# A graph network layer on one core: one product, one small vector operation and one gather put elsewhere in each engine's step

## Chip, cores and metric

The kernel runs on 1 core of one Trainium2 chip. The metric is the device time of one execution in microseconds (us). Before the change the median of 3 runs is 3450.36 us (3434.79 to 3455.89).

## What is computed

A layer of a graph network on 50,000 nodes of 256 numbers and 75,000 edges (sorted by their row node), followed by a residual sum and a second norm. Cut to what matters:

```python
h = jnp.concatenate([x[row], x[col]], axis=-1)
msgs = jax.nn.silu(h @ W1.T + b1) @ W2.T + b2
agg = jax.ops.segment_sum(msgs, row, num_segments=n_nodes)
cnt = jax.ops.segment_sum(jnp.ones((row.shape[0], 1), x.dtype), row, num_segments=n_nodes)
agg = agg / (cnt + 1e-08)
gi = agg @ w_ih.T + b_ih
gh = x @ w_hh.T + b_hh
r = jax.nn.sigmoid(i_r + h_r); z = jax.nn.sigmoid(i_z + h_z); n = jnp.tanh(i_n + r * h_n)
x_new = (1.0 - z) * n + z * x
x = _layernorm(x + (gamma * (x_new - mu) / jnp.sqrt(var + 1e-05) + beta))
```

## The kernel before

A first part (up to about 970 us) multiplies all nodes by the two halves of W1, writes the products to memory (xa_rows for the row node, xb_rows for the other), and sorts the edges into a table. The change does not touch it.

The second part is a software pipeline over 391 tiles of 128 nodes. Each tile has two rounds of up to 128 edges (FAST = 2). Each engine has its own list of stages with an offset: in step c the engine does the stages in the order of the list, each for tile c + offset. The function run writes this order out: some steps ahead, a loop of 63 rounds over six steps each (XS = 6), and the last steps. Engines are tied by semaphores alone. What an engine does within a step is strictly in the order of its list.

What matters here for one tile:
- GpSimd (POOL), **gather** (L1278): two indirect DMAs, one for each round of edges, fetch rows of xb_rows into the tile got, which has three buffers. **message_low** (L1291) subtracts the rounded message from the full one, 128x512, as soon as ScalarE's second silu (L1041) is there. **arguments** and **roots** (L1306, L1311) give 1/sqrt of the variances. **differ** (L1285) subtracts the candidate state from x and waits for ScalarE's cand (L1072). **fetch_slot** (L1270) copies the indices of three tiles, in every third step.
- VectorE (DVE), in the order of its list: mean_low, shift_row, residual_stats, **gated_difference** (L1149, needs differ), residual_moments, **select** (L1128, two operations on 16-bit numbers that build the one-hot selection), **new_state** (L1155), x_low, state_stats, norm_gamma, state_moments, **reset_gate** (L1136, tile u_sb), **candidate_input** (L1143, tile cand_in), **number** and **inverse** (L1172, L1176, the count of a tile's edges and its reciprocal), **add_destinations** (L1120, tile pre), add_beta, residual (L1202).
- ScalarE (ACT): after the gates it has **candidate** (L1072, tile cand) and behind it **scale_sum** (L1079, tile mean), which waits for inverse.
- TensorE (PE): **transpose_mean** (L989), hidden_gates and input_gates (L932, the large products), **sum_high** (L976) and **sum_low** (L981), which add the messages of a tile up in bank 3 and whose end number waits for, **spread_first** and **spread_second** (L966 and L967, each twice: the row node's part for the edges of the next tile, into bank 2), hidden_candidate, transposes (L919, L921). Sum_low waits for message_low, spread_second's end is what add_destinations waits for.
- SyncE issues the loads of x (four tiles ahead, once the difference and x + beta of six tiles before are done), of part, and the stores.

Of the kernel before, what the change touches and what calls it, by code (L numbers as in the profile page):

```python
# [36 lines left out]
NT = -(-N // P)  # L37
# [7 lines left out]
FAST = 2  # L45
# [22 lines left out]
def build(nc, x, src, dst, W1, b1, W2, b2, w_ih, w_hh, b_ih, b_hh, gamma, beta, out):  # L68
    ctx = ExitStack()
    with ctx:  # L70
# [86 lines left out]
        with ExitStack() as tmp:  # L157
            def tb(name, shape, dt):
                return tmp.enter_context(nc.sbuf_tensor("sb_" + name, shape, dt))
# [17 lines left out]
            with nc.Block() as block:  # L177
# [60 lines left out]
                @block.tensor  # L238
                def _(pe):
                    pe.wait_ge(const_made, 2)  # L240
                    for n, (loaded, _, _, blocks) in enumerate(banks_of):
                        pe.wait_ge(loaded, 16)
                        for b, (raw, o, col) in enumerate(blocks):
                            last = nc.tensor.transpose(banks[n][:, b * P:(b + 1) * P], raw[:, o, col:col + P], ident[:, :])
                        last.then_inc(w_transposed, 1)

                @block.scalar
                def _(act):
                    act.wait_ge(rows_ready, 2)
                    nc.scalar.activation(c_high[:, :], c_row[:, :], ACT.Copy).then_inc(rows_high, 1)  # L250
                    for n, (_, target, col, _) in enumerate(banks_of):
                        act.wait_ge(w_transposed, n + 1)
                        if target is None:
                            nc.scalar.activation(flat(wih_t)[:, col:col + 512], banks[n][:, :], ACT.Copy)
                        else:
                            nc.scalar.activation(flat(target[0])[:, col:col + 512], banks[n][:, :], ACT.Copy).then_inc(w_high, 1)
# [57 lines left out]
        with ExitStack() as tmp:  # L314
# [14 lines left out]
            rows = tb("rows", [P, 2, MT, D], F32)  # L329
# [323 lines left out]
        with ExitStack() as tmp:  # L653
# [171 lines left out]
            def run(eng, stages, lo, hi):  # L825
                def step(u, c):
                    for off, stage in stages:
                        if c + off >= 0 and (c >= LO and not isinstance(u, int) or c + off < NT):
                            stage(u, c + off)
                for c in range(lo, LO):  # L830
                    step(0, c)
                with eng.Fori(0, LOOPS) as u:
                    for c in range(LO, LO + XS):
                        step(u, c)
                for c in range(HI, hi):
                    step(0, c)
# [36 lines left out]
            with nc.Block() as block:  # L873
# [36 lines left out]
                def _(pe):  # L910
# [99 lines left out]

                    pe.wait_ge(rows_placed, 96)
                    with pe.If(rounds["PE"] <= FAST):
                        run(pe, ((-1, transpose_mean), (0, hidden_gates), (-1, input_gates), (0, sum_high), (1, spread_first), (0, sum_low), (1, spread_second),
                                 (0, hidden_candidate), (2, transposes)), -2, NT + 1)
                    with pe.Else():
                        in_turn(pe, (transposes, spread_first, spread_second, hidden_gates, sum_high, sum_low, further,
# [86 lines left out]
                def _(dve):  # L1103
# [145 lines left out]
                    with dve.If(rounds["DVE"] <= FAST):  # L1249
                        run(dve, ((-1, mean_low), (-5, shift_row), (-4, residual_stats), (-4, residual_stats_there),  # L1250
                                  (-2, gated_difference), (-4, residual_moments), (2, select), (-2, new_state), (1, x_low),
                                  (-2, state_stats), (-2, state_stats_there), (-3, norm_gamma), (-2, state_moments),
                                  (-1, reset_gate), (-1, candidate_input), (0, number), (0, inverse),
                                  (1, add_destinations), (-1, add_beta), (-3, residual)), -2, NT + 5)
                    with dve.Else():
                        in_turn(dve, (select, x_low, add_destinations, further, number, inverse, mean_low, reset_gate,
# [6 lines left out]
                def _(pool):  # L1263
# [9 lines left out]

                        pool.wait_ge(S["slot_ready"], group_there(u, c))

                    def gather(u, c):
                        for r in range(FAST):
                            pool.indirect_dma_start(got[:, c % 3, r * D:(r + 1) * D], None, xb_rows,  # L1278
                                                    bass.IndirectOffsetOnAxis(ap=slot[:, (c // GROUP) % 2, r, c % GROUP:c % GROUP + 1], axis=0)).then_inc(gathered[c % 3], 16)

                    def differ(u, c):
                        pool.wait_ge(S["cand_done"], XS * u + (c + 1))
                        if c >= 2:
                            pool.wait_ge(S["zd_done"], XS * u + (c - 1))
                        nc.gpsimd.tensor_tensor(diff[:, c % 2, :], xs[:, c % XS, :], cand[:, c % 2, :], ALU.subtract).then_inc(S["diff_done"], 1)  # L1285
# [64 lines left out]
                        nc.gpsimd.tensor_tensor(m_low[:, :], m_msg[:, :], m_high[:, 0:D].bitcast(F32), ALU.subtract).then_inc(S["m_low_done"], 1)  # L1350

                    with pool.If(rounds["POOL"] <= FAST):
                        run(pool, ((2, gather), (0, message_low), (3, slot_there), (-2, arguments), (-4, last_arguments),
                                   (-2, roots), (-4, last_roots), (-1, differ), (4, fetch_slot)), -4, NT + 5)
                    with pool.Else():
                        in_turn(pool, (fetch_slot, slot_there, apart, gather, message_low, further, differ,
                                       state_argument, state_root, residual_argument, residual_root), further)
# [23 lines left out]
```

## Time and profile before

| | before |
|---|---|
| median of 3 runs | 3450.36 us |
| the profiled execution, its span | 3457.28 us, 3455.6 us |
| PE busy, and weight loads | 3354.5 us (97%), 2985.8 us (86%) |
| DVE, ACT, POOL busy | 3040.9 (88%), 2368.5 (69%), 2579.8 us (75%) |
| mean granted TensorE clock | 0.995 |
| message_low, 391 times | 510.0 us, 1304 ns each |
| indirect gathers, 782 times | 789.0 us, 1009 ns each |
| DMA, mean over the span | 150 GB/s |

Busy is the time in which an engine had an instruction in work; matmuls overlap, so a busy PE need not be PE at its peak. "PEld" are the weight loads, which run beside the products. In a timeline a row gives the start in us, the length in us, the engine, the line, the operation, the tiles it writes and reads, how many equal ones are merged (x2: the length is that of all of them together) and, in square brackets, how long the engine had been idle before it and what ended that.

### The profile page before, as it was taken

What the parts mean: (1) busy time and instruction counts of PE and PEld (TensorE: products, weight loads), DVE (VectorE), ACT (ScalarE), POOL (GpSimd) and SP (SyncE); (2) the same over time, 40 slices, a digit from 0 to 9 for tenths busy, and PEclk for the clock granted to TensorE, in tenths of its full rate; (3) what the DMA queues carried; (4) which work ended last, traced back from release to release, by engine and by line L of the source; (5) the groups of instructions that cost most, each with busy time, mean ns of one, the idle gap of its engine ahead of it and who ended that gap; (6) DMA issues with size and microseconds to landing.
All of it is one profiled execution on the core that took longest, in us unless ns stands there. A gap on an engine that the chain in (4) does not pass through costs nothing.

```text
span 3455.6 us, 90153 instructions
## 1 busy us (share of the span) xinstructions
PE 3354.5 (97%) x22746; PEld 2985.8 (86%) x22747; DVE 3040.9 (88%) x10198; ACT 2368.5 (69%) x5982; POOL 2579.8 (75%) x3189
## 2 busy tenths in 40 slices
PE   6999999999899999999999999999999999999998
PEld 5888888888688888888888888888888888888887
DVE  5888888888589989999999999998999999999998
ACT  4666666666477777777777777777777777777776
POOL 3666666666577778777777877877787777877876
PEclk9999999999899999999999999999999999999999
DMA  5666666666434334443434334443443444443432
GB/s 168 240 237 240 234 237 238 243 233 235 165 119 124 121 118 127 121 125 118 124 121 124 122 120 124 124 124 120 126 124 121 121 125 124 122 124 121 126 120 89
DMA packets 271310, 517.69 MB, mean 150 GB/s; under 512 B 55334, under 2 KB 157766, under 8 KB 258856
## 3 DMA queue, kind: packets, MB, share of 16 engines
q1 hardware_dynamic: 214984, 414.38, 36.4%
q0 software_dynamic: 56288, 102.89, 10.0%
q8 instruction: 14, 0.23, 0.0%
q14 instruction: 24, 0.20, 0.0%
HBM read 311.44 MB, written 205.62 MB: 150 GB/s over the span
## 4 chain that ended last, share of the span: by engine, by line
PE 64%; DVE 4%; issue 2%; ACT 1%; POOL 1%; DMA 0%; SPq 0%; ACTq 0%; DVEq 0%; POOLq 0%
PE bank L932 43%; PE bank L989 5%; PE bank L981 2%; PE bank L967 2%; PE bank L966 2%; PE bank L976 2%; PE bank L995 2%; PE bank L919 2%; DVE sb_sel L1128 2%; PE bank L998 1%; PE bank L921 1%; ACT sb_mh L1025 1%; DVE sb_stats L1160 0%; ACT sb_mean L1079 0%; DVE sb_cand_in L1143 0%
## 5 line engine op out<-in xcount | busy, mean ns | idle before, releaser
L1278 POOL DMA_INDIRECT sb_got<-xb_rows,sb_slot x782 | 789.0, 1009 | 195.2 <-issue 192.2
L630 POOL DMA_INDIRECT edge_table<-sb_pay,sb_index x586 | 574.8, 981 | 196.4 <-issue 187.3
L932 PE MATMUL bank<-sb_whh,sb_xh 128*128 128x512 f32 (+1 forms) x3128 | 711.6, 350 | 0.0
L932 PE MATMUL bank<-sb_wc,sb_mh 128*128 128x512 f32 (+1 forms) x3128 | 682.1, 340 | 0.0
L932 PEld LDWEIGHTS bank<-sb_wc,sb_mh 128*128 128x128 f32 x3128 | 507.4, 188 | 88.8
L1291 POOL TENSOR_TENSOR sb_msg_l<-sb_msg,sb_msg_h 128x512 fp32r<-128x512 f32 x391 | 510.0, 1304 | 25.8 <-ACT sb_msg L1041 12.9
L932 PEld LDWEIGHTS bank<-sb_whh,sb_xh 128*128 128x128 f32 x3128 | 479.4, 189 | 41.3 <-issue 5.1
L1072 ACT ACTIVATE sb_cand<-sb_cand_in 128x256 f32<-128x256 f32 x391 | 163.5, 418 | 379.2 <-DVE sb_cand_in L1143 379.2
L932 PE MATMUL bank<-sb_wc,sb_ml 128*128 128x512 f32 (+1 forms) x1564 | 401.8, 338 | 0.0
L932 PE MATMUL bank<-sb_whh,sb_xl 128*128 128x512 f32 (+1 forms) x1564 | 400.6, 337 | 0.0
L1285 POOL TENSOR_TENSOR sb_diff<-sb_xs,sb_cand 128x256 f32<-128x256 f32 x391 | 286.1, 732 | 125.2 <-ACT sb_cand L1072 125.2
L1025 ACT ACTIVATE sb_mh<-bank 128x384 fp32r<-128x384 f32 x391 | 192.2, 491 | 260.7 <-PE bank L989 260.7
L1311 POOL TENSOR_TENSOR sb_rstd<-sb_arg,sb_columns 128x2 f32<-128x2 f32 (+1 forms) x393 | 284.6, 724 | 30.8
L548 DVE CUSTOM_DVE_ANT_0 sb_scratch<-bank,sb_onehot 128x392 f16<-128x392 f32 x586 | 304.8, 557 | 0.0
L932 PEld LDWEIGHTS bank<-sb_wc,sb_ml 128*128 128x128 f32 x1564 | 266.9, 188 | 36.5
L408 PE MATMUL bank<-sb_w1b,sb_xt_high 128*128 128x256 f32 x1564 | 297.9, 313 | 0.4 <-DVE sb_xt_low L555 0.4
L494 ACT ACTIVATE sb_rows<-bank 128x256 f32<-128x256 f32 x391 | 150.3, 384 | 212.7 <-PE bank L408 212.6
L932 PEld LDWEIGHTS bank<-sb_whh,sb_xl 128*128 128x128 f32 x1564 | 266.6, 188 | 33.5
L1106 DVE TENSOR_TENSOR sb_ml<-bank,sb_mh 128x256 fp32r<-128x256 f32 x391 | 166.2, 425 | 141.1 <-ACT sb_mh L1025 141.1
L1120 DVE TENSOR_TENSOR sb_pre<-bank,sb_got 128x512 f32<-128x512 f32 x391 | 270.4, 692 | 4.7 <-PE bank L967 3.3
L561 DVE TENSOR_TENSOR sb_parts<-bank,sb_parts 128x256 fp32r<-128x256 f32 x391 | 165.9, 424 | 115.1 <-ACT sb_parts L501 106.2
L1038 ACT ACTIVATE sb_msg_h<-sb_pre 128x512 fp32r<-128x512 f32 x391 | 252.5, 646 | 0.0
(148 smaller groups left out, 9432.0 us busy)
## 6 DMA issues: line engine op xcount, KB each, us to landing
sb_part<-xa_rows SPq DMA_DIRECT2D x390, 256.0 KB, 3.1
xa_rows<-sb_parts SPq DMA_DIRECT2D x97, 1024.0 KB
sb_xs<-in_x_dram SPq DMA_DIRECT2D x390, 128.0 KB, 2.0
out_dram<-sb_out_sb SPq DMA_DIRECT2D x390, 128.0 KB, 2.4
sb_x<-in_x_dram SPq DMA_DIRECT2D x97, 512.0 KB
xb_rows<-sb_rows SPq DMA_DIRECT2D x97, 512.0 KB, 2.7
sb_got<-xb_rows,sb_slot POOLq DMA_INDIRECT x782, 3.5
edge_table<-sb_pay,sb_index POOLq DMA_INDIRECT x586
```

The costliest lines, as they stand in the source:

```text
L408: last = nc.tensor.matmul(row_bank[q % 2][:, 0:D], xt[:, q % 2, d, :], w[:, d, :], start=False, stop=(n == 5), skip_group_check=True)
L548: nc.vector.tensor_tensor_reduce(out=scratch[:, half, :], in0=rank_bank[half][:, 0:NW], in1=onehot[:, q, half, :], scale=1.0, scalar=0.0, ...
L630: pool.indirect_dma_start(table, bass.IndirectOffsetOnAxis(ap=index[:, c % 2, n:n + 1], axis=0), pay[:, c % 2, n:n + 1], None, bounds_chec ...
L932: mm = nc.tensor.matmul(bank, left(k), right[:, k, a:z], start=first and n == 0, stop=last and n == 5, skip_group_check=put)
L989: last = nc.tensor.transpose(b_mean[:, k * P:(k + 1) * P], mean[:, c % 2, k * P:(k + 1) * P], ident[:, :])
L1025: nc.scalar.activation(mh[:, c % 2, :], b_mean[:, 0:3 * P], ACT.Copy).then_inc(S["mh_done"], 1)
L1038: nc.scalar.activation(msg_h[:, c % 2, :, 0:D], rows_of_pre, ACT.Silu).then_inc(S["silu_h_done"], 1)
L1120: nc.vector.tensor_tensor(pre[:, c % 2, :], b_pre[:, :], got[:, c % 3, :], ALU.add).then_inc(S["pre_ready"], 1)
L1278: pool.indirect_dma_start(got[:, c % 3, r * D:(r + 1) * D], None, xb_rows, bass.IndirectOffsetOnAxis(ap=slot[:, (c // GROUP) % 2, r, c % G ...
L1285: nc.gpsimd.tensor_tensor(diff[:, c % 2, :], xs[:, c % XS, :], cand[:, c % 2, :], ALU.subtract).then_inc(S["diff_done"], 1)
L1291: nc.gpsimd.tensor_tensor(msg_l[:, c % 2, :, :], msg[:, :, :], msg_h[:, c % 2, :, 0:D].bitcast(F32), ALU.subtract).then_inc(S["msg_l_done" ...
L1311: nc.gpsimd.tensor_tensor(rstd[:, c % 3, k], arg[:, c % 3, k], columns[:, 0:2][:, k], ALU.pow).then_inc(S["rstd_done"], 1)
```

## The change

TensorE's list has sum_low directly behind sum_high, ahead of both spreads. VectorE's list has number ahead of candidate_input. GpSimd's gather is split: the first of a tile's two gathers is issued ahead of the difference for the tile three on, the second stays at the head of the next step, for the same tile, which is then two on. Nothing is added or removed; the second list (in_turn), for tiles with more edges, still issues both together and is not run on these inputs.

```diff
--- before.py
+++ after.py
@@ -1010,7 +1010,7 @@
 
                     pe.wait_ge(rows_placed, 96)
                     with pe.If(rounds["PE"] <= FAST):
-                        run(pe, ((-1, transpose_mean), (0, hidden_gates), (-1, input_gates), (0, sum_high), (1, spread_first), (0, sum_low), (1, spread_second),
+                        run(pe, ((-1, transpose_mean), (0, hidden_gates), (-1, input_gates), (0, sum_high), (0, sum_low), (1, spread_first), (1, spread_second),
                                  (0, hidden_candidate), (2, transposes)), -2, NT + 1)
                     with pe.Else():
                         in_turn(pe, (transposes, spread_first, spread_second, hidden_gates, sum_high, sum_low, further,
@@ -1250,7 +1250,7 @@
                         run(dve, ((-1, mean_low), (-5, shift_row), (-4, residual_stats), (-4, residual_stats_there),
                                   (-2, gated_difference), (-4, residual_moments), (2, select), (-2, new_state), (1, x_low),
                                   (-2, state_stats), (-2, state_stats_there), (-3, norm_gamma), (-2, state_moments),
-                                  (-1, reset_gate), (-1, candidate_input), (0, number), (0, inverse),
+                                  (-1, reset_gate), (0, number), (-1, candidate_input), (0, inverse),
                                   (1, add_destinations), (-1, add_beta), (-3, residual)), -2, NT + 5)
                     with dve.Else():
                         in_turn(dve, (select, x_low, add_destinations, further, number, inverse, mean_low, reset_gate,
@@ -1273,10 +1273,16 @@
 
                         pool.wait_ge(S["slot_ready"], group_there(u, c))
 
-                    def gather(u, c):
-                        for r in range(FAST):
+                    def gather(u, c, rows=range(FAST)):
+                        for r in rows:
                             pool.indirect_dma_start(got[:, c % 3, r * D:(r + 1) * D], None, xb_rows,
                                                     bass.IndirectOffsetOnAxis(ap=slot[:, (c // GROUP) % 2, r, c % GROUP:c % GROUP + 1], axis=0)).then_inc(gathered[c % 3], 16)
+
+                    def gather_first(u, c):
+                        gather(u, c, (0,))
+
+                    def gather_second(u, c):
+                        gather(u, c, (1,))
 
                     def differ(u, c):
                         pool.wait_ge(S["cand_done"], XS * u + (c + 1))
@@ -1350,8 +1356,8 @@
                         nc.gpsimd.tensor_tensor(m_low[:, :], m_msg[:, :], m_high[:, 0:D].bitcast(F32), ALU.subtract).then_inc(S["m_low_done"], 1)
 
                     with pool.If(rounds["POOL"] <= FAST):
-                        run(pool, ((2, gather), (0, message_low), (3, slot_there), (-2, arguments), (-4, last_arguments),
-                                   (-2, roots), (-4, last_roots), (-1, differ), (4, fetch_slot)), -4, NT + 5)
+                        run(pool, ((2, gather_second), (0, message_low), (3, slot_there), (-2, arguments), (-4, last_arguments),
+                                   (-2, roots), (-4, last_roots), (3, gather_first), (-1, differ), (4, fetch_slot)), -4, NT + 5)
                     with pool.Else():
                         in_turn(pool, (fetch_slot, slot_there, apart, gather, message_low, further, differ,
                                        state_argument, state_root, residual_argument, residual_root), further)
```

TensorE within one step of the loop, before and then after. bank3 is the sum of the messages, bank2 the spread.

```order
L976 MATMUL bank3<-sb_msg_h,sb_sel 128x258 x2
L966 MATMUL bank2<-sb_part,sb_sel_t 128x256
L967 MATMUL bank2<-sb_part,sb_sel_t 128x256
L981 MATMUL bank3<-sb_msg_l,sb_sel 128x256 x2
L966 MATMUL bank2<-sb_part,sb_sel_t 128x256
```

```order
L932 MATMUL bank4<-sb_wc0,sb_ml 128x256 x2
L976 MATMUL bank3<-sb_msg_h,sb_sel 128x258 x2
L981 MATMUL bank3<-sb_msg_l,sb_sel 128x256 x2
L966 MATMUL bank2<-sb_part,sb_sel_t 128x256
L967 MATMUL bank2<-sb_part,sb_sel_t 128x256
L966 MATMUL bank2<-sb_part,sb_sel_t 128x256
```

The pair L981 moved ahead of two spread products.

VectorE, the end of a step in the loop, with what each row waits for, before and then after. sb_inv from a bank is number, sb_inv from sb_inv is inverse.

```order
L1143 SCALAR_TENSOR_TENSOR sb_cand_in<-sb_u_sb,bank 128x256 [waits cand_done,u_done]
L1172 TENSOR_SCALAR sb_inv<-bank 128x1 [waits sum_done]
L1175 REGISTER_ALU
L1176 RECIPROCAL sb_inv<-sb_inv 128x1 [waits inv_done]
L1120 TENSOR_TENSOR sb_pre<-bank,sb_got 128x512 [waits silu_f_done,gathered1,pre_done]
```

```order
L1172 TENSOR_SCALAR sb_inv<-bank 128x1 [waits sum_done]
L1143 SCALAR_TENSOR_TENSOR sb_cand_in<-sb_u_sb,bank 128x256 [waits cand_done,u_done]
L1175 REGISTER_ALU
L1176 RECIPROCAL sb_inv<-sb_inv 128x1 [waits inv_done]
L1120 TENSOR_TENSOR sb_pre<-bank,sb_got 128x512 [waits silu_f_done,gathered1,pre_done]
```

Number, with its wait for the sum, now stands between reset_gate and candidate_input.

GpSimd, from a step's slot copy to the next step's difference, before and then after (six lines were added above, so L1285, L1291, L1306 and L1311 are L1291, L1297, L1312 and L1317 after).

```order
L1270 COPY sb_slot<-sb_slots 128x12
L1278 DMA sb_got<-xb_rows,sb_slot 128x256 x2
L1288 REGISTER_ALU
L1291 TENSOR_TENSOR sb_msg_l<-sb_msg,sb_msg_h 128x512 [waits sum_done,silu_f_done]
L1274 REGISTER_ALU
L1306 TENSOR_TENSOR sb_arg<-sb_mv,sb_columns 128x2 [waits mv2_done,mv_done,slot_ready]
L1311 TENSOR_TENSOR sb_rstd<-sb_arg,sb_columns 128x2 [waits arg_done]
L1285 TENSOR_TENSOR sb_diff<-sb_xs,sb_cand 128x256 [waits zd_done,cand_done]
```

```order
L1278 DMA sb_got<-xb_rows,sb_slot 128x256
L1297 TENSOR_TENSOR sb_msg_l<-sb_msg,sb_msg_h 128x512 [waits sum_done,silu_f_done]
L1312 TENSOR_TENSOR sb_arg<-sb_mv,sb_columns 128x2 [waits mv2_done,mv_done,slot_ready]
L1317 TENSOR_TENSOR sb_rstd<-sb_arg,sb_columns 128x2 [waits arg_done]
L1278 DMA sb_got<-xb_rows,sb_slot 128x256
L1291 TENSOR_TENSOR sb_diff<-sb_xs,sb_cand 128x256 [waits zd_done,cand_done]
L1270 ISA [waits pre_ready,sel16_ready]
L1270 COPY sb_slot<-sb_slots 128x12
L1278 DMA sb_got<-xb_rows,sb_slot 128x256
```

One DMA stands ahead of message_low now, the other between the roots and the difference.

## Rows read from the trace of the kernel before

**Rows 1.** Busy us (instructions) of PE, PEld, DVE, ACT, POOL; clock, DMA; main loop.
```profile
1100.00:3400.00 2300.00, 2270.02 (x14717) 2023.84 (x14715) 2093.86 (x6822) 1676.78 (x3949) 1818.75 (x2275) 1.00 0.40 123
```

**Rows 2.** Waits over the whole trace: total us, how many, longest.
```profile
ACT sb_sel L1060 <- DVE sb_sel L1128: 39.2, 34, 2.2
...
PEld bank L989 <- ACT sb_mean L1079: 34.6, 34, 1.1
```

**Rows 3.** Timeline (start, length, engine) of a plain step, from one mean transpose to the next.
```profile
2205.33 0.31 PEld L989 LDWEIGHTS bank<-sb_ident,sb_mean 128*128 128x128 f32 x3
...
2209.87 0.42 DVE L1136 SCALAR_TENSOR_TENSOR sb_u_sb<-sb_trz,bank 128x256 f32<-128x256 f32 x1
...
2210.08 0.40 PE L981 MATMUL bank<-sb_msg_l,sb_sel 128*128 128x256 f32 x2
...
2210.33 0.42 DVE L1143 SCALAR_TENSOR_TENSOR sb_cand_in<-sb_u_sb,bank 128x256 f32<-128x256 f32 x1
...
2210.66 0.15 DVE L1172 TENSOR_SCALAR sb_inv<-bank 128x1 f32<-128x1 f32 x1
2210.78 0.42 ACT L1072 ACTIVATE sb_cand<-sb_cand_in 128x256 f32<-128x256 f32 x1 [0.98 <-DVE sb_cand_in L1143]
2210.85 0.17 DVE L1176 RECIPROCAL sb_inv<-sb_inv 128x1 f32<-128x1 f32 x1
...
2210.96 0.69 DVE L1120 TENSOR_TENSOR sb_pre<-bank,sb_got 128x512 f32<-128x512 f32 x1
...
2211.11 0.46 ACT L1079 ACTIVATE sb_mean<-bank,sb_inv 128x258 f32<-128x258 f32 x1
...
2211.48 0.28 PE L921 MATMUL bank<-sb_ident,sb_sel 128*128 128x128 f16 x2
...
2211.61 0.31 PEld L989 LDWEIGHTS bank<-sb_ident,sb_mean 128*128 128x128 f32 x3
```

**Rows 4.** Timeline, TensorE, where the mean was ready early.
```profile
2347.48 0.28 PE L921 MATMUL bank<-sb_ident,sb_sel 128*128 128x128 f16 x2
...
2347.59 0.50 PE L989 MATMUL bank<-sb_ident,sb_mean 128*128 128x128 f32 x3
```

**Rows 5.** Timeline, VectorE and GpSimd, in a step with a long select.
```profile
2245.12 0.95 POOL L1278 DMA_INDIRECT sb_got<-xb_rows,sb_slot  x1 [0.31 <-issue]
...
2245.59 1.76 DVE L1128 TENSOR_SCALAR sb_sel<-sb_lane,sb_slot 128x128 f16<-128x128 f16 x2
...
2246.10 1.20 POOL L1291 TENSOR_TENSOR sb_msg_l<-sb_msg,sb_msg_h 128x512 fp32r<-128x512 f32 x1
```

**Rows 6.** Timeline, the same place of a plain step, with the difference's consumer L1149.
```profile
2207.35 0.96 POOL L1278 DMA_INDIRECT sb_got<-xb_rows,sb_slot  x1 [0.30 <-issue]
2207.36 0.45 DVE L1149 SCALAR_TENSOR_TENSOR sb_zd<-sb_trz,sb_diff 128x256 f32<-128x256 f32 x1
...
2208.12 0.41 DVE L1155 SCALAR_TENSOR_TENSOR sb_xn<-sb_zd,sb_cand 128x256 f32<-128x256 f32 x1
...
2208.34 1.26 POOL L1291 TENSOR_TENSOR sb_msg_l<-sb_msg,sb_msg_h 128x512 fp32r<-128x512 f32 x1
```

**Rows 7.** Timeline of a step in which the gathers had ended sooner.
```profile
3402.01 0.96 POOL L1278 DMA_INDIRECT sb_got<-xb_rows,sb_slot  x1 [0.30 <-issue]
...
3402.94 0.38 DVE L1128 TENSOR_SCALAR sb_sel<-sb_lane,sb_slot 128x128 f16<-128x128 f16 x2
...
3403.23 1.48 POOL L1291 TENSOR_TENSOR sb_msg_l<-sb_msg,sb_msg_h 128x512 fp32r<-128x512 f32 x1 [0.26 <-ACT sb_msg L1041]
3403.24 0.42 DVE L1155 SCALAR_TENSOR_TENSOR sb_xn<-sb_zd,sb_cand 128x256 f32<-128x256 f32 x1
```

**Rows 8.** Timeline, GpSimd, another step of that kind.
```profile
1487.72 1.49 POOL L1291 TENSOR_TENSOR sb_msg_l<-sb_msg,sb_msg_h 128x512 fp32r<-128x512 f32 x1
```

**Rows 9.** Timeline, GpSimd, roots and difference of a plain step.
```profile
2210.22 0.73 POOL L1311 TENSOR_TENSOR sb_rstd<-sb_arg,sb_columns 128x2 f32<-128x2 f32 x1
2211.28 0.73 POOL L1285 TENSOR_TENSOR sb_diff<-sb_xs,sb_cand 128x256 f32<-128x256 f32 x1 [0.33 <-ACT sb_cand L1072]
```

## The prediction, made before the run

> **What bounds the kernel now.** I read the busy time by stretch first, then the waits, then the timeline of single steps. From 1100 to 3400 us, inside the loop over the 391 tiles, TensorE is busy for 2270 of 2300 us [rows 1]. At most 30 us of idle time are left there for anyone to win. The list of waits says where TensorE stops: at the transposes of the mean, L989, 34 times, 34.6 us in all. Nearly the same number of times, 34, and 39.2 us in all, ScalarE waits for VectorE's select, L1128 [rows 2]. These are the same steps, and they are the only stall of size.
>
> A plain step shows a second, thin bound. ScalarE's mean ends at 2211.11 + 0.46 = 2211.57 and the weight load of the transposes starts at 2211.61, so it starts when the mean is handed over [rows 3]. From the selection's transposes (L921) to those of the mean it is 2211.48 to about 2211.62, 0.14 us; where the mean was ready early it is 2347.48 to 2347.59, 0.11 us [rows 3, 4]. So TensorE waits about 0.03 us in every plain step, and the chain of one step, 2211.61 − 2205.33 = 6.28 us [rows 3], runs u_sb, cand_in, cand, mean, transposes. **Whatever delays cand_in delays the whole loop**, by its full length.
>
> The long stall has its cause in GpSimd. In a bad step the second gather ends at 2245.12 + 0.95 = 2246.07, message_low starts at 2246.10, and the selects, started at 2245.59, last 1.76 us instead of 0.38 [rows 7]: they end at 2247.35, message_low at 2246.10 + 1.20 = 2247.30 [rows 5]. In a plain step the same gather ends at 2208.31 and message_low starts at 2208.34, again directly behind it, and nothing is held up [rows 6]. The two engines thus compete for access at a point where a few hundredths of a microsecond decide, and VectorE loses in about 32 of 391 steps.
>
> **The change part by part.**
>
> *GpSimd: one gather leaves the head of the step.* Before message_low stand then 0.96 us of gather instead of two (with the 0.30 us between them). The roots end at 2210.22 + 0.73 = 2210.95 [rows 9]. With the issue gap of 0.30 [rows 6] the first gather runs to about 2212.3, and the difference, which had started at 2211.28 [rows 9], runs from 2212.3 to 2213.0, 1 us later. Its consumer on VectorE, L1149, stands at 2207.36 + 6.28 = 2213.64 [rows 3, 6]: 0.6 us are left, so this costs nothing. Without that cover every microsecond of lateness would be VectorE's. Behind the difference stand fetch_slot (needed two steps later), and on SyncE's queue the load of x four tiles ahead, which has more than a step in hand. The second gather then runs from 2213.3 to 2214.3. Message_low can't start before ScalarE's silu hands over; in the step of rows 7 its gather ended at 3402.97 and it waited 0.26 us for silu, to 3403.23. Its start lay 0.01 us ahead of new_state's [rows 7]; in the frame of the plain step that is 2208.12 + 6.28 = 2214.39 [rows 3, 6], and the gather ends just ahead of it.
>
> So the layout after is that of rows 7 and 8: the gather has ended, message_low asks at the start of new_state (3403.23 against 3403.24) and gives way: it lasts 1.48 us and 1.49 us [rows 7, 8] instead of 1.26 [rows 6], the selects last 0.38 and new_state 0.42 [rows 7]. It still ends where it did: 3404.71 is 1.47 us behind new_state's start, as 2209.60 is 1.48 us behind that of the plain step. I take it that the bad step goes: **−39 us** [rows 2]. Bounds: −39 (all go) and 0 (all stay); a new loss is a rival below.
>
> *TensorE: sum_low ahead of the four spread products.* Nothing is added. L981's pair moves up by two products, 2210.08 to 2209.84 (0.12 us each), and ends at 2210.24. Message_low's end, 2209.60 [rows 6], still lies ahead of its weight load at about 2209.73, by 0.13 us. The spread products end where they did. Cost **0**; if message_low were later by more than that, TensorE would stand still for the excess.
>
> *VectorE: number ahead of candidate_input.* The count is ready at 2210.24 + 0.04 (hand-over, as mean to load) = 2210.28. VectorE could take it at 2209.87 + 0.33 = 2210.20, the spacing of cand_in and inv [rows 3]. So it starts at 2210.28. The next instruction follows such a one-column operation at 0.11 us (reciprocal 2210.85, pre 2210.96), so cand_in starts at about 2210.39 instead of 2210.33. That is +0.06 us on the thin chain, and the mean does not profit from the earlier inverse: mean starts 0.33 us behind cand, while the reciprocal had ended 0.09 us before, at 2211.02 [rows 3]. Bounds: 0 (if number fits into the gap between u_sb and cand_in) and 0.12 (if a whole operation and its wait are added). I take 0.05 on average, since the step at the loop's branch has slack of its own: 391 × 0.05 = **+20 us**. Add_destinations comes some 0.1 us sooner, which nobody waits for.
>
> *Sum*: 3457.3 (the profiled execution, 0.2% above the median 3450.4; the runs reach from 3434.8 to 3455.9, as a varying number of bad steps would give) − 39 + 20 = 3438; **3437 us**, 0.4% under the median. Without bad steps the time should also vary less.
>
> **Rivals.**
>
> *Number is free and the inverse is what the mean waits for.* For it: the reciprocal ends only 0.09 us ahead of the mean. Against it: hand-overs between VectorE and ScalarE take 0.03 us (cand_in's end 2210.75, cand 2210.78) [rows 3]. Then the 0.03 us of waiting go too: 3457 − 39 − 12 = **3406**.
>
> *The bad steps stay as many.* The collision would then depend on the select alone and not on the gather directly ahead of message_low. Against it: rows 7 and 8. 3457 + 20 = **3477**.
>
> *Slower: message_low collides in a regular kind of step.* In every third step fetch_slot stands between the difference and the second gather and pushes it some 0.2 to 0.3 us towards the selects, where message_low follows directly again. For it: the point at which VectorE loses is not explained, and the layout is fixed, so that a kind of step that loses once loses always. Against it: the gather of rows 8's step and that of rows 7 end at different distances, and neither loses. 130 steps at 39.2/34 = 1.15 us are +150: **3588**. It decides from 39 colliding steps on: (3485 − 3438)/1.2.
> The Trainium skill (SBUF — State Buffer, Who interferes with whom) says that VectorE's fast two-port operations and GpSimd hold a shared pair of ports exclusively and that whoever issues first keeps it for the whole instruction. By it message_low, asking at 3403.23 just ahead of new_state, should block that operation. The trace disagrees in rows 7: new_state lasts 0.42 us. If nevertheless each of 391 steps lost 1.15 us, the time would be 3438 + 450 = 3888; chance 3 in 100, within this rival.
>
> **How the numbers follow.** Forecast 55 in 100, own range 3418 to 3465 (number at 0 to 0.12 us). First rival 18, second 9, third 18 (3 of them for the extreme). About 1% is what a measurement of this kernel tells from no change, 3416 to 3485 here. Faster: 17, nearly all of the first rival. Slower: 18 and 1 of the second, 19. Same: 64. The range 3402 to 3490 takes in the forecast and the first two rivals and leaves out the third.
>
> **What would show it.** Right: the waits for the select at L1128 gone from the list; message_low lasting near 1.48 us or starting well behind its gather; the difference about 1 us later with no wait at L1149; cand_in 0.05 to 0.1 us later behind u_sb; a plain step of 6.33 us with the transposes still starting 0.04 us behind the mean. Wrong: selects over 1.5 us long in one step of three, or TensorE waiting at L981 for message_low.

## The result and the profile after

The changed kernel runs in 3430.99 us (median of 15 runs, 3429.26 to 3433.85), the kernel before beside it in 3455.89 us (15 runs, 3434.79 to 3466.18): a ratio of 0.9928, 95% interval 0.9916 to 0.9940. That is 25 us less, under the 1% that was set as the bound of a change. The forecast was 3437. The spread fell from 31 us to under 5.

The first part of the page of the kernel after:

```profile
span 3430.3 us, 90152 instructions
...
PE 3355.9 (98%) x22746; PEld 2992.2 (87%) x22747; DVE 3057.0 (89%) x10198; ACT 2363.8 (69%) x5982; POOL 2678.5 (78%) x3189
```

TensorE's work is the same 3355 us; the 25 us came out of the time in which it stood still. The waits over the whole trace (engine and line that waited, whom for: total us, times, longest), to be read against [rows 2]:

```profile
POOL sb_msg_l L1297 <- ACT sb_msg L1041: 81.8, 258, 4.4
...
ACT sb_sel L1060 <- DVE sb_sel L1128: 2.2, 1, 2.2
...
PEld bank L989 <- ACT sb_mean L1079: 1.5, 2, 1.1
```

ScalarE waited 34 times, 39.2 us, for the select; now once, at the very start. TensorE's waits for the mean of that kind are gone with them, 34.6 us to 1.5. New is that message_low (L1297 after) waits for ScalarE's silu: GpSimd is there first now.

A plain step of the kernel after, from one mean transpose to the next, against [rows 3] and [rows 6 to 9]:

```profile
1498.32 0.31 PEld L989 LDWEIGHTS bank<-sb_ident,sb_mean 128*128 128x128 f32 x3
...
1498.84 0.92 POOL L1291 TENSOR_TENSOR sb_diff<-sb_xs,sb_cand 128x256 f32<-128x256 f32 x1
...
1499.91 0.97 POOL L1278 DMA_INDIRECT sb_got<-xb_rows,sb_slot  x1 [0.16 <-issue]
...
1500.78 0.39 DVE L1128 TENSOR_SCALAR sb_sel<-sb_lane,sb_slot 128x128 f16<-128x128 f16 x2
...
1501.07 1.48 POOL L1297 TENSOR_TENSOR sb_msg_l<-sb_msg,sb_msg_h 128x512 fp32r<-128x512 f32 x1 [0.19 <-ACT sb_msg L1041]
1501.08 0.41 DVE L1155 SCALAR_TENSOR_TENSOR sb_xn<-sb_zd,sb_cand 128x256 f32<-128x256 f32 x1
...
1502.81 0.40 PE L981 MATMUL bank<-sb_msg_l,sb_sel 128*128 128x256 f32 x2
1502.85 0.42 DVE L1136 SCALAR_TENSOR_TENSOR sb_u_sb<-sb_trz,bank 128x256 f32<-128x256 f32 x1
...
1503.25 0.16 DVE L1172 TENSOR_SCALAR sb_inv<-bank 128x1 f32<-128x1 f32 x1
...
1503.33 0.42 DVE L1143 SCALAR_TENSOR_TENSOR sb_cand_in<-sb_u_sb,bank 128x256 f32<-128x256 f32 x1
...
1504.09 1.00 POOL L1278 DMA_INDIRECT sb_got<-xb_rows,sb_slot  x1 [0.19 <-issue]
1504.11 0.46 ACT L1079 ACTIVATE sb_mean<-bank,sb_inv 128x258 f32<-128x258 f32 x1
...
1504.62 0.31 PEld L989 LDWEIGHTS bank<-sb_ident,sb_mean 128*128 128x128 f32 x3
...
1504.82 0.64 DVE L1202 SCALAR_TENSOR_TENSOR sb_o_sb<-sb_g_sb,sb_rstd,sb_xbeta 128x256 f32<-128x256 f32 x1
```

The step is 1504.62 − 1498.32 = 6.30 us, 6.28 before. Cand_in starts 0.48 us behind u_sb where it was 0.46, and still the transposes' weight load starts 0.05 us behind the mean (1504.57). Message_low starts 0.01 us ahead of new_state (L1155), lasts 1.48 us, and new_state is not touched (0.41): the layout of [rows 7]. The selects have the pair to themselves (0.39). Number starts 0.04 us behind L981's end and only 0.08 us ahead of cand_in.

Groups of the page that moved (busy us, mean ns of one):

```profile
L1297 POOL TENSOR_TENSOR sb_msg_l<-sb_msg,sb_msg_h 128x512 fp32r<-128x512 f32 x391 | 564.1, 1443 | 85.2 <-ACT sb_msg L1041 81.8
...
L1291 POOL TENSOR_TENSOR sb_diff<-sb_xs,sb_cand 128x256 f32<-128x256 f32 x391 | 359.2, 919 | 13.7 <-ACT sb_cand L1072 3.1
...
L1202 DVE SCALAR_TENSOR_TENSOR sb_o_sb<-sb_g_sb,sb_rstd,sb_xbeta 128x256 f32<-128x256 f32 x391 | 295.0, 754 | 0.0
```

Message_low went from 1304 to 1443 ns, since it now gives way to new_state in most steps. Two groups I had not counted with: the difference, 0.73 us in [rows 9], is 919 ns, and the residual L1202, 0.48 us in most steps before, is 754 ns. In the step above the residual starts at 1504.82, while the first gather runs until 1505.09, and ends only at 1505.46 instead of after 0.48 us. The difference stands directly behind the first gather now, and takes 0.92 us (1498.84).

In two of the six kinds of step of the loop, those behind a slot copy (L1270), message_low still starts 0.02 to 0.03 us behind its gather. In one of the two the selects are through in 0.39 us; the other is the nearest to the old layout:

```profile
1487.65 1.00 POOL L1278 DMA_INDIRECT sb_got<-xb_rows,sb_slot  x1 [0.16 <-issue]
...
1488.18 0.47 DVE L1128 TENSOR_SCALAR sb_sel<-sb_lane,sb_slot 128x128 f16<-128x128 f16 x2
...
1488.67 1.28 POOL L1297 TENSOR_TENSOR sb_msg_l<-sb_msg,sb_msg_h 128x512 fp32r<-128x512 f32 x1
```

The gather ends at 1488.65, message_low starts at 1488.67, the selects had started at 1488.18 and last 0.47. No select is lost in this kind of step, but by hundredths of a microsecond: its second select starts 0.33 us ahead of the gather's end (median), and in the kernel before about half of those at 0.35 were lost.

### The profile page after: what moved, and what is told of

Same layout as the page of the kernel before. It is cut to its first block, busy times and chain, and to the rows that moved or that the text cites. A ratio compares the mean times of both kernels' runs of the same rounds, so it can differ in the third digit from the quotient of the medians.

```text
span 3430.3 us, 90152 instructions
## 1 busy us (share of the span) xinstructions
PE 3355.9 (98%) x22746; PEld 2992.2 (87%) x22747; DVE 3057.0 (89%) x10198; ACT 2363.8 (69%) x5982; POOL 2678.5 (78%) x3189
## 4 chain that ended last, share of the span: by engine, by line
PE 71%; DVE 1%; issue 0%; POOL 0%; ACT 0%; DMA 0%; SPq 0%; POOLq 0%; DVEq 0%; ACTq 0%
PE bank L932 47%; PE bank L989 5%; PE bank L981 3%; PE bank L966 3%; PE bank L967 3%; PE bank L976 3%; PE bank L995 3%; PE bank L919 2%; PE bank L998 1%; PE bank L921 1%; POOL sb_msg_l L1297 0%; DMA sb_part<-xa_rows 0%; DVE sb_xn L1155 0%; ACT sb_mh L1025 0%; DVE sb_stats L1160 0%
## 5 line engine op out<-in xcount | busy, mean ns | idle before, releaser
L1278 POOL DMA_INDIRECT sb_got<-xb_rows,sb_slot x782 | 779.4, 997 | 143.5 <-issue 129.2
L1297 POOL TENSOR_TENSOR sb_msg_l<-sb_msg,sb_msg_h 128x512 fp32r<-128x512 f32 x391 | 564.1, 1443 | 85.2 <-ACT sb_msg L1041 81.8
L1291 POOL TENSOR_TENSOR sb_diff<-sb_xs,sb_cand 128x256 f32<-128x256 f32 x391 | 359.2, 919 | 13.7 <-ACT sb_cand L1072 3.1
L1317 POOL TENSOR_TENSOR sb_rstd<-sb_arg,sb_columns 128x2 f32<-128x2 f32 (+1 forms) x393 | 283.2, 721 | 30.8
L1202 DVE SCALAR_TENSOR_TENSOR sb_o_sb<-sb_g_sb,sb_rstd,sb_xbeta 128x256 f32<-128x256 f32 x391 | 295.0, 754 | 0.0
```

The lines of the kernel that those rows point to most:

```text
L1202: nc.vector.scalar_tensor_tensor(out=o_sb[:, c % 3, :], in0=g_sb[:, c % 2, :], scalar=rstd[:, c % 3, 0:1], in1=xbeta[:, c % 3, :], op0=ALU ...
L1297: nc.gpsimd.tensor_tensor(msg_l[:, c % 2, :, :], msg[:, :, :], msg_h[:, c % 2, :, 0:D].bitcast(F32), ALU.subtract).then_inc(S["msg_l_done" ...
L1317: nc.gpsimd.tensor_tensor(rstd[:, c % 3, k], arg[:, c % 3, k], columns[:, 0:2][:, k], ALU.pow).then_inc(S["rstd_done"], 1)
```

## Experiments

Two theories were at stake. A: the gain is the end of the collisions between the select and message_low, and number ahead of cand_in costs what it delays the chain by. B: the gain comes from the sum and the count being ready sooner.

**GpSimd's edit alone.** TensorE's and VectorE's lists as before:

```diff
-(0, sum_high), (0, sum_low), (1, spread_first), (1, spread_second),
+(0, sum_high), (1, spread_first), (0, sum_low), (1, spread_second),
...
-(-1, reset_gate), (0, number), (-1, candidate_input), (0, inverse),
+(-1, reset_gate), (-1, candidate_input), (0, number), (0, inverse),
```

> Of the three edits only GpSimd's: the first gather ahead of the difference, the second at the head of the next step; TensorE and VectorE as before. Theory A (the gain is the end of the collisions between select and message_low, and number ahead of candidate_input costs a few hundredths of a microsecond per step): no select over 1 us long, a plain step of 6.27 us as before, 3456 - 39 = about 3417 us, some 14 us faster than the changed kernel. Rival B (the gain comes from the sum and the count being ready sooner, the gather only makes room): about 3456 us as before, or at least slower than the changed kernel's 3431.

Measured: 3414.6 us (3413.15 to 3418.77), on a chip on which the kernel before took 3477.91; ratio 0.982 (0.9806 to 0.9833). That is theory A's 3417 and not B's. Its waits have one line on the select:

```profile
ACT sb_sel L1060 <- DVE sb_sel L1128: 2.2, 1, 2.2
```

The whole gain is this edit's, and it is larger alone than in company. The kernel before differs by chip, 3437 to 3478 us in the four comparisons of this study; the changed kernel, which has no long selects, hardly does (3431.0 and 3431.9 on two chips).

**TensorE's and VectorE's edits without GpSimd's.**

```diff
-(2, gather_second), (0, message_low),
+(2, gather), (0, message_low),
...
-(3, gather_first), (-1, differ),
+(-1, differ),
```

> TensorE's and VectorE's edit without GpSimd's: sum_low early, number ahead of candidate_input, both gathers at the head of the step. Theory A: bad steps go on (some 20 to 60 of them) and every step is 0.04 us longer: 3456 + 15 = about 3471 us. Rival B: about 3431 us, as fast as the changed kernel.

Measured: 3454.88 us beside 3477.91, ratio 0.9937 (0.9923 to 0.9950). Neither number holds: I had expected the long selects to go on.

```profile
DVE sb_inv L1172 <- PE bank L981: 23.9, 93, 4.1
...
ACT sb_sel L1060 <- DVE sb_sel L1128: 2.4, 2, 2.2
```

They are gone, and number waits for the sum 93 times, where it waits 5 times in the kernel before and 8 times in the changed one. GpSimd's timeline in one of these steps shows why:

```profile
1492.46 0.39 POOL L1270 COPY sb_slot<-sb_slots 128x12 int32 x1
...
1494.37 0.96 POOL L1278 DMA_INDIRECT sb_got<-xb_rows,sb_slot  x1 [0.30 <-issue]
1495.36 1.20 POOL L1291 TENSOR_TENSOR sb_msg_l<-sb_msg,sb_msg_h 128x512 fp32r<-128x512 f32 x1
```

The slot copy lasts 0.39 us, as nearly all of them do in this kernel; in the kernel before they last 0.19 or 0.47 us, about half each. The second gather then ends at 1495.33 and message_low at 1496.56, too late for the early sum_low. In the two kinds of step with a slot copy the selects now run well before the gather's end. In three of the other four kinds the gather still ends over them, but the second select starts 0.23 us ahead of its end, where the kernel before has 0.31 to 0.35, and they last 0.43 us or less. So a collision needs a certain phase, and a shift of a tenth of a microsecond is enough to end it.

In the timeline the two kinds with the slot copy take 6.48 and 6.47 us (medians), against 6.31 and 6.32 in the changed kernel. Over their 124 steps that is some 20 of the 24 us between this kernel and the changed one.

**VectorE's edit alone.**

```diff
-(-1, reset_gate), (-1, candidate_input), (0, number), (0, inverse),
+(-1, reset_gate), (0, number), (-1, candidate_input), (0, inverse),
```

> VectorE's edit alone: number ahead of candidate_input, while the sum is still finished 0.24 us later by TensorE. Theory A (cand_in lies on the chain that sets the step): number waits for the sum until about 4.57 us into the step (counted from the copy of the mean), cand_in starts at 4.66 instead of 4.39, each step 0.27 us longer: 3456 + 105 = about 3561 us. Rival B (cand_in has slack, TensorE alone sets the step): about 3456 us.

Measured: 3523.14 us, ratio 1.0135 (1.0119 to 1.0151).

```profile
PEld bank L989 <- ACT sb_mean L1079: 102.1, 327, 1.1
DVE sb_inv L1172 <- PE bank L981: 92.0, 390, 4.1
...
ACT sb_sel L1060 <- DVE sb_sel L1128: 2.4, 2, 2.2
```

Number waits for the sum in 390 of 391 steps, and TensorE for the mean. The long selects are gone here too, which I had not put in. Against the 3415 us of a kernel without them it is +108 us, 0.28 us per step: the 0.27 that was foreseen. The traces say the same: cand_in starts 0.73 us behind u_sb instead of 0.46, and most kinds of step take 6.53 to 6.56 us instead of 6.27 (medians). The total of 3561 us was too high, since it counted the long selects in. Cand_in has no slack; theory A's chain is shown, B's is not.

**TensorE's edit alone.**

```diff
-(0, sum_high), (1, spread_first), (0, sum_low), (1, spread_second),
+(0, sum_high), (0, sum_low), (1, spread_first), (1, spread_second),
```

> TensorE's edit alone: sum_low directly behind sum_high. Theory A: nothing waits for the sum sooner, TensorE has the same work: 3456 us, no change beyond 0.3%. Rival B: faster, by up to the 25 us of the whole change. A small loss is possible where message_low ends late and TensorE stands at L981.

Measured: 3478.46 us beside 3477.91, ratio 0.9998 (0.9987 to 1.0010). The waits for the select stay, and one wait is new:

```profile
ACT sb_sel L1060 <- DVE sb_sel L1128: 48.2, 41, 2.2
...
PEld bank L981 <- POOL sb_msg_l L1291: 18.8, 68, 1.5
```

An earlier sum alone gains nothing. But the equal times do not show that it costs nothing: TensorE stands at sum_low and waits for message_low in 68 steps, 18.8 us, where it did so in 5 steps, 5.7 us, in the kernel before. One kind of step takes 6.43 us for it instead of 6.27. This is the small loss that the expectation allowed for. The kernel before was not profiled on this chip, so whether fewer long selects made up for these 13 us stays open; the 34 waits of [rows 2] are of another chip. With GpSimd's edit beside it the wait at sum_low is back to 5 steps.

**The changed kernel with VectorE's edit undone, and the changed kernel again, on one chip.**

```diff
-(-1, reset_gate), (0, number), (-1, candidate_input), (0, inverse),
+(-1, reset_gate), (-1, candidate_input), (0, number), (0, inverse),
```

> The changed kernel with VectorE's edit undone: GpSimd's split gather and TensorE's early sum_low stay, number stands behind candidate_input again. Theory A (number ahead of candidate_input costs what it delays cand_in by, and the early sum alone is worth nothing): as fast as the kernel with GpSimd's edit alone, about 3415 us, 16 us under the changed kernel. Rival B (the early sum is worth something beside the gather): clearly under 3415. Rival C (message_low now ends too late for the early sum_low in some kinds of step, and TensorE stands at L981): 3420 or more.

> The changed kernel again, on the same chip as the kernels beside it, so that they can be compared with it directly. All theories: 3431 us, no select over 1 us; on this chip the kernel before may differ from 3456, since the number of its bad steps varies from chip to chip (3478 on the last one).

Measured: 3419.17 us (3417.04 to 3419.89) without VectorE's edit, 3431.91 (3429.75 to 3434.19) with it; the kernel before 3440.36. VectorE's edit costs 12.7 us, 0.033 us per step. In the kernel without it:

```profile
1499.21 0.42 DVE L1136 SCALAR_TENSOR_TENSOR sb_u_sb<-sb_trz,bank 128x256 f32<-128x256 f32 x1
...
1499.67 0.42 DVE L1143 SCALAR_TENSOR_TENSOR sb_cand_in<-sb_u_sb,bank 128x256 f32<-128x256 f32 x1
```

Cand_in starts 0.46 us behind u_sb, as before the change. Against the 3414.6 us of GpSimd's edit alone there are 4.6 us left; that one ran on another chip, TensorE waits at sum_low in 5 steps in both, and the cause stays open. The changed kernel's ratio here is 0.9976 (0.9966 to 0.9986), not 0.9928: how much the change brings depends on how many bad steps the kernel before has on that chip.

**A small operation between the second gather and message_low.** In the kernel before:

```diff
                     def message_low(u, c):
+                        nc.gpsimd.tensor_tensor(spare[:, 2 + c % XS:3 + c % XS], lane[:, 0:1], lane[:, 0:1], ALU.add)
                         pool.wait_ge(S["silu_f_done"], XS * u + (c + 1))
```

> The kernel before with one more tiny GpSimd operation (one column, about 0.2 us) between the second gather and message_low, nothing else changed. Theory A (the collision needs message_low to start directly behind a gather that holds up the selects): message_low starts 0.15 to 0.25 us later and behind the selects, no select over 1 us, about 3417 us; TensorE reaches L981 at 4.03 us into the step and message_low ends at about 3.9, so it hardly waits, but in the one kind of step where it ended at 3.99 it now ends at 4.2 and costs up to 0.2 us, 63 times: up to 3430. Rival B (message_low collides wherever it starts near the selects): long selects stay, 3456 to 3480 or more.

Measured: 3507.22 us, ratio 1.0183 (1.0162 to 1.0203): rival B. "Directly behind a gather" is not the condition. The long selects stay, 30 of them, in the kind of step that had them before. And new_state is lost 43 times in another kind, which had never lost before:

```profile
1500.46 0.29 POOL L1288 TENSOR_TENSOR sb_spare<-sb_lane 128x1 f32<-128x1 f32 x1
...
1500.60 1.29 POOL L1292 TENSOR_TENSOR sb_msg_l<-sb_msg,sb_msg_h 128x512 fp32r<-128x512 f32 x1
1500.63 1.55 DVE L1155 SCALAR_TENSOR_TENSOR sb_xn<-sb_zd,sb_cand 128x256 f32<-128x256 f32 x1
```

The selects are through (0.38 us), but now the small operation starts ahead of new_state, message_low follows at 1500.60, and new_state, started at 1500.63, is held for the whole of it: 1.55 us instead of 0.42. In such a step GpSimd has one operation directly behind the other while VectorE's asks, and the one in front need not be a gather. In 16 of the 43 new_state had started 0.09 us ahead of message_low and lost all the same.

**Scale_sum ahead of candidate on ScalarE**, in the changed kernel:

```diff
-(-1, gates), (-1, candidate), (0, scale_sum)), -2, NT + 5)
+(-1, gates), (0, scale_sum), (-1, candidate)), -2, NT + 5)
```

> The changed kernel with ScalarE's scale_sum ahead of candidate, so that the mean no longer stands behind cand_in and cand. Theory A (the chain of a step is cand_in, cand, mean): the mean starts behind the reciprocal, 0.2 us sooner, and TensorE no longer waits for it at L989: step 6.24 instead of 6.30 us, 3431 - 24 = about 3407 us. Rival B (TensorE alone sets the step, the handing over at L989 is a coincidence): 3431 us. Rival C (cand 0.35 us later delays the difference and new_state): slower than 3431.

Measured: 3537.62 us, ratio 1.0280 (1.0266 to 1.0294). The part that was foreseen came: the steps of four kinds in six are shorter, some at 6.20 us instead of 6.30. In the other two VectorE loses twice:

```profile
1525.70 1.00 POOL L1278 DMA_INDIRECT sb_got<-xb_rows,sb_slot  x1 [0.19 <-issue]
...
1526.45 1.33 DVE L1202 SCALAR_TENSOR_TENSOR sb_o_sb<-sb_g_sb,sb_rstd,sb_xbeta 128x256 f32<-128x256 f32 x1
...
1526.73 0.75 POOL L1291 TENSOR_TENSOR sb_diff<-sb_xs,sb_cand 128x256 f32<-128x256 f32 x1
...
1529.02 1.20 POOL L1297 TENSOR_TENSOR sb_msg_l<-sb_msg,sb_msg_h 128x512 fp32r<-128x512 f32 x1
1529.03 1.41 DVE L1128 TENSOR_SCALAR sb_sel<-sb_lane,sb_slot 128x128 f16<-128x128 f16 x2
```

The residual (L1202) starts 0.25 us ahead of the first gather's end (1526.70). The difference, from 1526.73, gets in ahead of it, and the residual lasts 1.33 us. That makes VectorE late, so the selects, started at 1529.03, come to lie against message_low at 1529.02 and last 1.41 us.

**The same swap without VectorE's edit** (with TensorE's, and without):

```diff
-(-1, reset_gate), (0, number), (-1, candidate_input), (0, inverse),
+(-1, reset_gate), (-1, candidate_input), (0, number), (0, inverse),
...
-(-1, gates), (-1, candidate), (0, scale_sum)), -2, NT + 5)
+(-1, gates), (0, scale_sum), (-1, candidate)), -2, NT + 5)
```

> GpSimd's and TensorE's edit with VectorE's undone, and ScalarE's scale_sum ahead of candidate. What the last kernel with that swap showed: TensorE's step falls to 6.20 us, but the residual (L1202) then lies under the end of the first gather with the difference directly behind it, loses, and in every third step the select loses as well. Theory A (whether VectorE loses depends on a few hundredths of a microsecond between its start and the gather's end): the residual starts 0.1 us later here, nearer to the gather's end, so the pattern of bad steps is another one; if they go altogether 391 x 0.05 us less than 3419, about 3400; if every third step stays bad about 3530. Rival B (the swap itself is harmful, whatever the phases, since cand comes later): 3530 us or so, with the same kinds of step bad.

> GpSimd's edit alone plus scale_sum ahead of candidate. Theory A: as the kernel beside it, the sum being ready 0.24 us later; the mean then ends at about 5.57 us into the step, just in time for TensorE (5.62): step 6.21 to 6.24 us, 3395 to 3400 us if no step is bad, up to 3530 if every third is. Rival B (TensorE's early sum matters once the mean no longer stands behind cand): slower than the kernel with both by 0.05 us per step or more.

Measured: 3917.55 and 3917.07 us, ratio 1.1401 for both. All expectations were far too low, and neither theory had this case; TensorE's early sum makes no difference here either. The residual now loses in 387 of 391 steps and the select in 380, which comes late behind it:

```profile
1610.38 1.00 POOL L1278 DMA_INDIRECT sb_got<-xb_rows,sb_slot  x1 [0.19 <-issue]
...
1611.03 1.43 DVE L1202 SCALAR_TENSOR_TENSOR sb_o_sb<-sb_g_sb,sb_rstd,sb_xbeta 128x256 f32<-128x256 f32 x1
...
1611.41 0.76 POOL L1291 TENSOR_TENSOR sb_diff<-sb_xs,sb_cand 128x256 f32<-128x256 f32 x1
```

It starts 0.35 us ahead of the gather's end (1611.38) and ends behind the difference. This is the layout fixed to the bad side: against the 3419 us without the swap it is 1.27 us in each of 391 steps.

**The first gather between arguments and roots**, ScalarE swapped, TensorE and VectorE as before:

```diff
-(3, slot_there), (-2, arguments), (-4, last_arguments),
-(-2, roots), (-4, last_roots), (3, gather_first), (-1, differ), (4, fetch_slot)), -4, NT + 5)
+(3, slot_there), (-2, arguments), (-4, last_arguments),
+(3, gather_first), (-2, roots), (-4, last_roots), (-1, differ), (4, fetch_slot)), -4, NT + 5)
```

> GpSimd's edit with the first gather between arguments and roots instead of behind the roots, VectorE and TensorE as before, and scale_sum ahead of candidate. Theory A (what holds up the residual is the end of a gather, what beats it is the GpSimd operation directly behind): the gather now ends at about 5.4 us, ahead of the residual at 5.96, so it holds up nothing; the difference starts as before at about 6.1, and the second gather at 7.0, so message_low starts well behind it: no select over 1 us, step 6.21 to 6.24, about 3398 us. Rival B (the difference or the roots beat the residual just as well): bad steps, 3450 or more.

Measured: 4047.84 us, ratio 1.1776 (1.1760 to 1.1792): rival B. The first gather is out of the residual's way, as intended, and the residual still loses, in 386 of 391 steps:

```profile
1630.33 0.96 POOL L1278 DMA_INDIRECT sb_got<-xb_rows,sb_slot  x1 [0.47 <-issue]
...
1631.31 0.74 POOL L1317 TENSOR_TENSOR sb_rstd<-sb_arg,sb_columns 128x2 f32<-128x2 f32 x1
...
1631.43 1.61 DVE L1202 SCALAR_TENSOR_TENSOR sb_o_sb<-sb_g_sb,sb_rstd,sb_xbeta 128x256 f32<-128x256 f32 x1
...
1632.02 0.74 POOL L1291 TENSOR_TENSOR sb_diff<-sb_xs,sb_cand 128x256 f32<-128x256 f32 x1
```

The gather had ended at 1631.29. The residual starts during the roots (L1317) and ends at 1633.04, behind the difference, which starts 0.59 us after it. In 245 steps another of VectorE's operations with two inputs, L1149, loses as well. It starts just ahead of the second gather's end, and message_low behind the gather gets in first:

```profile
1632.92 1.02 POOL L1278 DMA_INDIRECT sb_got<-xb_rows,sb_slot  x1 [0.16 <-issue]
...
1633.87 1.60 DVE L1149 SCALAR_TENSOR_TENSOR sb_zd<-sb_trz,sb_diff 128x256 f32<-128x256 f32 x1
1633.97 1.21 POOL L1297 TENSOR_TENSOR sb_msg_l<-sb_msg,sb_msg_h 128x512 fp32r<-128x512 f32 x1
```

**New_state ahead of the selects**, in the kernel before:

```diff
-(-4, residual_moments), (2, select), (-2, new_state), (1, x_low),
+(-4, residual_moments), (-2, new_state), (2, select), (1, x_low),
```

> The kernel before with VectorE's new_state ahead of the selects, nothing else. Theory A (bad steps come from the phase between VectorE's instructions and the gather's end with message_low directly behind it, to a few hundredths of a microsecond): with other instructions at that place the kinds of bad steps and their number are clearly different, none at all (3417 us) or one kind of step or several bad throughout (63 x 1.2 = 76 us each, 3490 and more). Rival B (a loss is a chance event, some 10% of the steps whatever stands there): 30 to 50 bad steps, as in the kernel before beside it.

Measured: 3947.10 us, ratio 1.1488 (1.1470 to 1.1506). No chance event: 381 of 391 steps have a long select now.

```profile
1611.77 0.96 POOL L1278 DMA_INDIRECT sb_got<-xb_rows,sb_slot  x1 [0.30 <-issue]
...
1612.65 1.53 DVE L1128 TENSOR_SCALAR sb_sel<-sb_lane,sb_slot 128x128 f16<-128x128 f16 x2
1612.76 1.20 POOL L1291 TENSOR_TENSOR sb_msg_l<-sb_msg,sb_msg_h 128x512 fp32r<-128x512 f32 x1
```

The select starts at 1612.65, 0.08 us ahead of the gather's end (1612.73). Message_low starts at 1612.76, later than the select, and gets in first; the selects last 1.53 us.

## Why the prediction was right, and where not

One reading in the prediction is wrong, though the forecast does not rest on it. In the plain step of [rows 6] it says that nothing is held up. The selects of that step, which the rows leave out, last 0.51 us, until just behind the gather's end at 2208.31:

```profile
2207.82 0.51 DVE L1128 TENSOR_SCALAR sb_sel<-sb_lane,sb_slot 128x128 f16<-128x128 f16 x2
```

In four of the six kinds of step of the kernel before they last 0.47 to 0.51 us (medians) instead of 0.39. VectorE was held at the gather's end there, and in the bad steps message_low got in as well.

The parts of the sum and the rivals:

- *TensorE waits 0.03 us in every plain step, and the chain runs over cand_in*: the chain is right; 0.27 us more at cand_in made 0.28 us per step. The 0.03 us may be too small: in the changed kernel with scale_sum ahead of candidate, three kinds of step that lose nothing take 6.19 to 6.22 us (medians) instead of 6.28. They stand between bad steps there, so this is not shown.
- *The bad steps go, −39 us*: right in size; the waits for the select fell by 37 us. Right in mechanism for most steps, message_low arriving with new_state and giving way, as in [rows 7, 8]. In two kinds of six, those behind a slot copy, it still follows its gather directly. The forecast left them out and the slower rival named them; that they do not lose either is luck, as the forecast had not looked at them.
- *Number costs 0.05 us per step, +20 us*: the term was too large. It measured 12.7 us, 0.033 per step. The step that failed is the spacing of 0.11 us behind a one-column operation, taken from the reciprocal and pre; cand_in follows number at 0.08 us.
- *TensorE's move costs 0*: right in the changed kernel, where TensorE waits for message_low at sum_low in 5 steps as before. It is so by GpSimd's edit: without it the excess that the prediction named came, 13 us in 63 more steps, though the ratio of that run is 0.9998.
- *The difference 1 us later costs nothing*: right; no wait at L1149 shows. But "the difference" was looked at only for who waits for it. That the gather ahead of it would lie beside the residual was not seen. Here it cost nothing that shows, since VectorE waits for ScalarE's copy of the mean in 323 steps anyway, but the swaps show that this is the place where the kernel can lose 500 us.
- *Sum*: 3457 − 39 + 20 = 3438 against 3432.0 for the profiled execution; with 12.7 for the 20 it is 3431.
- *The slower rival* (a regular kind of step loses throughout) did not come, but it was rightly kept: with one more swap on ScalarE two kinds of six lose throughout, and with VectorE's edit undone nearly every step, at 1.27 us per step. What loses first there is the residual against the difference, which no rival had. That those 3917 us lie near the 3888 us of the extreme case is chance, as that was priced for new_state against message_low.
- *The time varies less*: right.

The best kernel of the study is GpSimd's edit alone: 3414.6 us, 16 us under the changed kernel, though measured on another chip; with TensorE's edit, on the changed kernel's own chip, 12.7 us under it.

## What to carry to other kernels

When an engine's operation lasts three times its usual time in a few steps of a regular loop, look at what the other engine of the pair does in that instant, and at the layout of the steps that do not lose: it says what the next layout will do. A gain that rests on a phase of a few hundredths of a microsecond can be turned over by any later edit, even one that shortens the critical chain, so time such edits singly and together. And a small operation put ahead of one on the chain costs its spacing in every step, however soon its own result is wanted.

## What the hardware showed that was not expected

A VectorE operation that is held up by the end of a GpSimd gather does not always get its turn when the gather ends. The next GpSimd operation, if it stands directly behind, can get in first although it starts later in the profile. The gather is not needed for it: the residual at 1631.43 lasted through the roots and then through the difference.

How far ahead of the gather's end VectorE's operation starts does not settle it:

- The select at 0.08 us (1612.65) lost, and so it did in most steps of that kernel. L1149 at the same 0.08 us lost in 238 steps and did not in 66.
- The residual lost in the kernels with the swap, at 0.25 us in the step shown of the one (median 0.27) and at 0.35 us in that of the other (median 0.42). In the changed kernel, at 0.27 us in the step shown (median 0.42), it is held but then comes before the difference in all but 5 steps.
- In the kernel before, the second select at 0.35 us lost in 32 steps of one kind and did not in the other half of them. At 0.31 or 0.32 us it never lost.

The profile gives the starts of the operations. It does not show when each of them asked for access, so message_low may have asked before the select that it beat. No run here tells.

The Trainium skill (SBUF — State Buffer, Who interferes with whom) says that whoever issues first keeps the shared pair for its whole instruction and that the other is blocked. That the holder keeps it throughout agrees with the traces: the selects end 0.05 us behind message_low in [rows 5]. But starting first did not help the select at 1612.65 against message_low at 1612.76. With message_low 0.01 us ahead, the selects at 1529.03 lost, while new_state in [rows 7] did not. By the same section an operation with two inputs meets only GpSimd's reads; here the residual is held to the end of a gather (1504.82 to 1505.46), while new_state beside a gather's end was not ([rows 6]: 0.41 us). What tells these two apart was not tried.
